# Attention: slots of probabilities turned two at a time, and the fold of the sums of squares behind the first pair, in the keys' bank

### What does this kernel compute?

```python
q = rms_norm((hidden @ Wq).reshape(B, S, 16, 128), q_norm_w)
k = rms_norm((context @ Wk).reshape(B, S_enc, 4, 128), k_norm_w)
v = (context @ Wv).reshape(B, S_enc, 4, 128)
k, v = repeat(k, 4), repeat(v, 4)
scores = einsum('bqhd,bkhd->bhqk', q, k) / sqrt(128)
out = einsum('bhqk,bkhd->bqhd', softmax(scores), v)
x = x + out.reshape(B, S, 2048) @ Wo
```

### Which lines change?

A table `TURN_AT` says which slots TensorE turns in a sub-step: slots 1 and 2 at sub-step 0, slots 3 and 4 at 2, slots 5 and 6 at 4, and slot 0 of the next head at 6; before, one slot was turned at each of the sub-steps 0 to 6. ScalarE's copies and VectorE's subtractions keep one slot for each sub-step. The fold moves from the end of sub-step 0 to behind the first pair of turns, and its output from the end of the score bank `s_ps[1]` to the end of `kT_ps`, the keys' bank; the wait for its reader moves from the fourth score piece to the first chunk of keys. On VectorE the last sum of squares and the reading of the mean squares move ahead of `output` and of the scaling of scores.

```diff
--- before.py
+++ after.py
@@ -396,6 +396,8 @@
     VALUE_AT = [{0: 0, 2: 1, 4: 2, 6: 3}, {0: 4, 2: 5, 4: 6}]
 
     SUM_AT = {3: 0, 4: 1, 5: 2, 6: 3}
+
+    TURN_AT = {0: (0, 1), 2: (2, 3), 4: (4, 5), 6: (6,)}
 
     SPLIT_AT = {(1, 2): 0, (1, 6): 1, (2, 1): 2, (2, 2): 3}
 
@@ -471,7 +473,7 @@
         kT_ps = m.psum("kT_ps", [P, 512])
         o_ps = m.psum("o_ps", [P, ROWS])
 
-        sums_ps = s_ps[1][:, PIECE:PIECE + BLOCKS]
+        sums_ps = kT_ps[:, PIECE:PIECE + BLOCKS]
 
         consts = m.sem("consts")
         w_loaded = m.sem("w_loaded")
@@ -877,6 +879,10 @@
                         dve.wait_ge(pT_hi_ready, at(b, h, off, NS, i + 1))
                         dve.tensor_tensor(pT[:rows, bank, 0:n, 1], pT_ps[bank][:rows, 0:n], pT[:rows, bank, 0:n, 0],
                                           ALU.subtract).then_inc(pT_lo_ready, 1)
+                    if norm and j == 0:
+                        mean_squares(b, h)
+                    if project and j == NS - 1:
+                        sum_squares(b, h, 2, SUM_AT[j])
                     if values and j == NS - 1:
                         output(b, h)
                     if scores and j in SCORES:
@@ -887,8 +893,6 @@
                         values_lo(b, h, VALUE_AT[h % 2][j])
                     if scores and j in SCORES:
                         scale_scores(b, h, *SCORES[j][1])
-                    if norm and j == 0:
-                        mean_squares(b, h)
                     if values and j == 1:
                         denominators(b, h)
                     if (values or norm) and j == 1:
@@ -904,7 +908,7 @@
                         dve.tensor_scalar(shift[:, q:q + 1], row_max[:, q:q + 1],
                                           rqb[:, h * QT + q:h * QT + q + 1], -1.0, ALU.mult, ALU.mult
                                           ).then_inc(shift_ready, 1)
-                    if project and j in SUM_AT:
+                    if project and j in SUM_AT and j < NS - 1:
                         sum_squares(b, h, 2, SUM_AT[j])
 
             pipeline(dve, step)
@@ -914,7 +918,7 @@
             pe.wait_ge(consts, 5 + Q32)
             pe.wait_ge(w_lo_ready, 2)
 
-            def project_keys(b, h, g):
+            def project_keys(b, h, g, norm):
 
                 hh = (h + 2) % KH
                 a, z = CHUNKS[g]
@@ -923,6 +927,9 @@
 
                 wait_from(pe, kT_raw_ready, at(b, h, 2, NC, g))
                 wait_from(pe, k_squared, at(b, h, 2, NC, g))
+                if norm and g == 0:
+
+                    pe.wait_ge(k_ms_ready, at(b, h, 1, Q32, Q32))
                 n = 0
                 for w, cs in ((wk_hi, c_hi), (wk_hi, c_lo), (wk_lo, c_hi)):
                     for c in range(C):
@@ -953,19 +960,15 @@
             def fold_sums(b, h):
 
                 pe.wait_ge(k_summed, at(b, h, 1, NC, NC))
-
-                wait_from(pe, s_copied, at(b, h, 0, NSC, 0))
                 pe.matmul(sums_ps, fold[:].rearrange("p r e -> p (r e)"), k_part[:], start=True, stop=True
                           ).then_inc(sums_ready, 1)
 
-            def score_piece(b, h, q, c, norm):
+            def score_piece(b, h, q, c):
                 n = ORDER.index((q, c))
                 a, z = CHUNKS[c]
                 pe.wait_ge(kT_lo_ready, at(b, h, 0, NC, c + 1))
                 pe.wait_ge(q_lo_ready, at(b, h, 0, 1, 1))
                 wait_from(pe, s_copied, at(b, h, 0, NSC, n - 1))
-                if norm and n == 3:
-                    pe.wait_ge(k_ms_ready, at(b, h, 1, Q32, Q32))
                 for i, (x, y) in enumerate(((q_hi, kT_hi), (q_hi, kT_lo), (q_lo, kT_hi))):
                     last = pe.matmul(s_bank(n)[:, 0:z - a], x[:, h, q * P:(q + 1) * P], y[:, h % 2, a:z],
                                      start=i == 0, stop=i == 2)
@@ -1004,12 +1007,15 @@
 
             def step(b, h, scores, values, project, norm):
                 for j in range(NS):
-                    if scores if j == NS - 1 else values:
-                        turn_probs(b, h, j)
+                    for k in TURN_AT.get(j, ()):
+                        if scores if k == NS - 1 else values:
+                            turn_probs(b, h, k)
+                    if norm and j == 0:
+                        fold_sums(b, h)
                     if scores and j in SCORES:
-                        score_piece(b, h, *SCORES[j][0], norm)
+                        score_piece(b, h, *SCORES[j][0])
                     if project and j in KEY_AT:
-                        project_keys(b, h, KEY_AT[j])
+                        project_keys(b, h, KEY_AT[j], norm)
                     if j == 0:
                         if project:
                             project_values(b, h, VALUE_AT[h % 2][j])
@@ -1020,10 +1026,8 @@
                             add_values(b, h, j)
                         if project and j in VALUE_AT[h % 2]:
                             project_values(b, h, VALUE_AT[h % 2][j])
-                    if norm and j == 0:
-                        fold_sums(b, h)
                     if scores and j in SCORES:
-                        score_piece(b, h, *SCORES[j][1], norm)
+                        score_piece(b, h, *SCORES[j][1])
 
             pipeline(pe, step)
```

### What did one profiled run look like?

How to read it: one execution, slowest core, us unless ns; L and a number is a source line. 1 busy time by engine, 2 the same in 40 slices (tenths; PEclk the granted TensorE clock), 3 DMA queues, 4 the chain that set the end, 5 groups by cost and what they waited for, 6 DMA issues and landing times. The chain is left out here.

```text
span 3611.1 us, 81938 instructions
## 1 busy us (share of the span) xinstructions
PE 3256.1 (90%) x22408; PEld 3098.8 (86%) x22408; DVE 2475.9 (69%) x6789; ACT 2078.4 (58%) x4096; POOL 1541.1 (43%) x1207
## 2 busy tenths in 40 slices
PE   7789999999999999999999999999999967773364
PEld 5579999999999999999999999999999967662353
DVE  7567777777777777777777777777777754554122
ACT  5456666666666666666666666666666642220232
POOL 1354444344444444444444444344444421455685
PEclk9889999999999999999999999999999989886787
DMA  3322222222222222222222222222222144320587
GB/s 124 124 89 80 75 74 74 81 78 75 74 82 93 76 80 74 80 78 75 74 80 78 75 74 74 80 78 75 74 82 95 58 120 104 78 51 12 144 201 192
DMA packets 248379, 314.51 MB, mean 87 GB/s; under 512 B 98432, under 2 KB 199936, under 8 KB 248064
## 3 DMA queue, kind: packets, MB, share of 16 engines
q1 hardware_dynamic: 223232, 244.41, 21.5%
q10 hardware_dynamic: 8704, 52.50, 4.1%
q0 software_dynamic: 16384, 16.89, 2.6%
HBM read 261.69 MB, written 52.05 MB: 87 GB/s over the span
## 5 line engine op out<-in xcount | busy, mean ns | idle before, releaser
L657 POOL TENSOR_TENSOR attn_kT_lo<-attn_kT_raw,attn_kT_hi 128x416 fp32r<-128x416 f32 (+1 forms) x512 | 497.7, 972 | 933.6 <-DVE attn_kT_hi L791 933.6
L878 DVE TENSOR_TENSOR attn_pT<-attn_pT 128x512 fp32r<-128x512 f32 (+1 forms) x896 | 575.9, 643 | 125.1 <-ACT attn_pT L760 112.9
L1001 PE MATMUL attn_o_ps<-attn_pT,attn_v_hi 128*128 128x256 f32 (+1 forms) x3328 | 641.5, 284 | 7.9 <-DVE attn_pT L878 2.4
L863 DVE CUSTOM_DVE_ANT_0 attn_probs<-attn_s,attn_row_b 128x416 f32<-128x416 f32 (+1 forms) x1024 | 570.7, 567 | 56.7 <-PE attn_s L970 56.4
L718 ACT ACTIVATE attn_probs<-attn_probs,attn_shift,attn_rqb 128x801 f32<-128x801 f32 (+1 forms) x512 | 537.7, 1050 | 76.0 <-DVE attn_shift L904 76.0
L1001 PEld LDWEIGHTS attn_o_ps<-attn_pT,attn_v_hi 128*128 128x128 f32 (+1 forms) x3328 | 548.8, 188 | 34.4 <-DVE attn_pT L878 25.0
L760 ACT ACTIVATE attn_pT<-attn_pT 128x512 fp32r<-128x512 f32 (+1 forms) x896 | 500.6, 559 | 127.6 <-PE attn_pT L984 123.6
L827 DVE TENSOR_TENSOR attn_v_lo<-attn_v,attn_v_hi 128x512 fp32r<-128x512 f32 (+1 forms) x448 | 292.4, 653 | 379.3 <-ACT attn_v_hi L742 379.3
L984 PE MATMUL attn_pT<-attn_ident,attn_probs 128*128 128x128 f32 (+1 forms) x3328 | 512.7, 273 | 2.1 <-ACT attn_probs L718 0.6
L742 ACT ACTIVATE attn_v_hi<-attn_v 128x512 fp32r<-128x512 f32 (+1 forms) x448 | 254.3, 568 | 392.8 <-PE attn_v L948 330.0
L1001 PE MATMUL attn_o_ps<-attn_pT,attn_v_lo 128*128 128x256 f32 (+1 forms) x1664 | 464.7, 279 | 0.0
(11 more groups left out here) (199 smaller groups left out, 6436.9 us busy)
## 6 DMA issues: line engine op xcount, KB each, us to landing
attn_row_b<-scratch_rows SPq DMA_DIRECT2D x128, 544.0 KB, 3.8
attn_row_b<-scratch_rows SPq DMA_DIRECT2D x128, 416.0 KB, 3.6
attn_c_raw<-ctxT ACTq DMA_DIRECT2D x32, 1602.0 KB, 7.5
scratch_qT<-query_qw SPq DMA_DIRECT2D x16, 1024.0 KB, 4.4
attn_q_raw<-scratch_qT SPq DMA_DIRECT2D x32, 512.0 KB, 3.3
scratch_oT<-attn_oT SPq DMA_DIRECT2D x128, 128.0 KB, 1.8
rec_oT<-scratch_oT SPq DMA_DIRECT2D x32, 512.0 KB, 6.9
scratch_rows<-attn_factors_T SPq DMA_DIRECT2D x520, 1.9 KB, 1.3
```

What stands on the lines that cost most here:

```text
L657: pool.tensor_tensor(kT_lo[:, h % 2, a:z], kT_raw[:, g % 2, 0:z - a], kT_hi[:, h % 2, a:z], ALU.subtract).then_inc(kT_lo_ready, 1)
L863: dve.tensor_tensor_reduce(out=probs[:, h % 2, q, a:z], in0=s_bank(n)[:, 0:z - a], in1=krb[:, a:z], scale=1.0, scalar=LOWEST, op0=ALU.mult ...
L878: dve.tensor_tensor(pT[:rows, bank, 0:n, 1], pT_ps[bank][:rows, 0:n], pT[:rows, bank, 0:n, 0], ALU.subtract).then_inc(pT_lo_ready, 1)
L1001: last = pe.matmul(o_ps[:], v[:n, hh // 2, t, head], pT[:n, bank, i, low], start=t == 0 and n3 == 0, stop=t == NT - 1 and n3 == 2)
```

### How long did it take before?

| | before |
|---|---|
| time, median of 3 runs | 3612.39 us (3612.02 to 3613.83) |
| the profiled execution | 3612.89 us, span 3611.1 us |
| TensorE matmul busy | 3256.1 us, 90% of the span |
| VectorE busy | 2475.9 us, 69% |
| ScalarE busy | 2078.4 us, 58% |
| GpSimd busy | 1541.1 us, 43% |
| from 300 to 2800 us: TensorE busy | 2494.80 of 2500 us, granted clock 1.00 |
| from 300 to 2800 us: VectorE, ScalarE busy | 1940.26 and 1671.62 us |

### Faster or slower?

Slower: a run takes 4.4% more time than it did.

The changed kernel took 3771.55 us (median of 4 runs, 3768.49 to 3773.93) beside 3612.72 us before (median of 4 runs too, 3612.02 to 3613.83): a ratio of 1.0439, 95% interval 1.0421 to 1.0457, or 159 us more. The prediction had 3715 us and a range up to 3750.

What follows compares the result with a forecast made beforehand. TensorE was taken as the bound, busy 2,494.8 of 2,500 us. From 3612 us, minus 42 saved, plus waits of 49, 51, 25 and 27, came 3722, set to 3715 for overlap; range 3650 to 3750.

Steps and rivals of the forecast that it cites:

- a matmul right behind turns: On TensorE, a matmul behind float32 turns or the fold costs 0.09 us more; four fewer a step save 42 us.
- The four waits: New waits of TensorE on work of VectorE and ScalarE: 49, 51, 25 and 27 us more.
- Slot 2 into an even head: Slot 2 and the fold wait for VectorE's subtraction of slot 0: 0.77 us every second step, 49 us.
- The third score piece into an odd head: Mean-square readings (0.79 us) delay the scaling that frees its bank; TensorE arrives about 0.4 us early: 25 us.
- The turns of sub-steps 2 and 4: Slot 6, turned right behind slot 5, waits for VectorE's subtraction of slot 4: 0.4 us each step, 51 us.
- The short slot: Added behind an unchanged ScalarE chain; moving its turn and saving its exit lengthen TensorE's wait: 0.2 us a step, 27 us.
- That some waits would overlap: Some of TensorE's new waits coincide, so the forecast was set at 3715 us instead of the summed 3722.
- One reading: Length of a step of one head in the attention, read as 22.4 us.
- The rival: ScalarE and VectorE empty the banks in time, leaving only saved exits: 3571 us; faster by over 0.2% given 0.12.

### Why was the prediction right in direction and too low?

The main cause of the outcome: the change moved turns and the fold on TensorE, while ScalarE and VectorE still worked one slot for each sub-step (and VectorE now read the mean squares ahead of the scores), so TensorE, which had next to no idle time, now waits for them in every step. The weight loads' waits for VectorE and ScalarE rose from 16.6 to 136.9 us between 500 and 2900 us, which makes some 145 of the 159 us over the whole loop; from start to start on TensorE the same places lost 157 us. With the pairs alone the kernel took 3728.83 us beside 3607.86, with the fold and VectorE's new order alone 3714.91.

**The step that failed: a matmul right behind turns was taken to cost 0.09 us more, so the change should save four of these a step, 42 us.** It saved nothing. The row behind the turns is 0.44 us instead of 0.35 because the last turn is still under way. Four turns with that rest take 0.435 us, 0.109 each; eight in a row run from 1510.64 to 1511.51 (the next matmul's first row at 1511.43 and 0.27 to the one behind it, where 0.19 is usual), 0.87 us, again 0.109 each. With the turns of slots 1 to 5 cut in two, the second half behind the next matmul, there are five more changes from turns to other matmuls in a step; that kernel took 3626.2 us beside 3607.86, 18 us more where a real price of 0.085 us would have made it 54. From start to start, a turned slot and the score piece behind it took 1.01 us with the turns cut in two and 1.02 us in the kernel before. The Trainium skill ("Perfetto Trace Analysis", section "Tensor Engine Instruction (MATMUL, LD_WEIGHTS)") says that a TensorE row begins where the data prefetch begins and that its end is estimated from the size of the instruction, not measured. So the length of a row is no measure of its work, and that agrees with the unchanged sum. That the size alone sets the length does not: matmuls of one size show 0.44 and 0.35 us here.

**The four waits, 152 us together, were right in the sum (157 measured), in part by luck: errors in the terms cancel.** The terms:

- Slot 2 into an even head waits for the subtraction of slot 0, the fold for its last sum behind that: predicted 49 us, measured 0.63 x 64 = 40. With only slots 1 and 2 paired and the fold left alone the kernel took 3645.05 us beside 3611.02, 34 us more.
- The third score piece into an odd head waits because the mean squares are read first: predicted 25 us, measured 0.45 x 64 = 29.
- The turns of sub-steps 2 and 4: predicted 51 us, all at slot 6. Measured 13 there (0.06 and 0.14 a step), but 45 (0.35 and 0.36) at the last score piece, 58 together. The prediction saw that a turn of 0.44 us leaves the time ahead of slot 6, and missed that the last score piece, which waits for an earlier link of the same chain of VectorE, loses that time first and takes up most of the wait. With only slots 3 and 4 paired the kernel took 3657.84 us beside 3611.02, nearly all of it there (0.35 us a step, 45 of the 47 us), though no turn waited.
- The short slot, behind an unchanged chain of ScalarE: predicted 27 us, measured (0.22 + 0.23) x 64 = 29. With only slots 5 and 6 paired the kernel took 3644.26 us beside 3611.02, 33 us more; a part of that stands ahead of the turn of slot 0, which waits for ScalarE's exponential.

**That some waits would overlap, so 3715 instead of 3722, was wrong too.** Only the last score piece and slot 6 hang on one chain, and together they cost 58 us where 51 was set. The other waits lie apart: three kernels with a single pair each lost 34, 47 and 33 us, which makes 114 of the 121 us of all pairs. Without the saving and without that rounding, 3612 + 152 = 3764 us, beside 3771.55 measured. What overlapped was counted already: the fold's wait, 1.1 us where the fold was moved without the pairs, lies mostly under that of slot 2.

One reading was wrong without consequence: a step of one head took 21.4 us before, not 22.4, and no term of the sum uses it.

**The rival, that ScalarE and VectorE would run ahead since they idle often (3571 us),** fell. Their idle time (VectorE is busy 72% of the stretch after, 78% before) lies in pieces ahead of data that others still have to make. Between 500 and 2900 us of the changed kernel, VectorE waited 395.3 us for ScalarE's high part of the values and 134.0 us for its copies of the turned slots, and ScalarE waited 321.6 and 307.5 us for the values and keys of TensorE. That another order of VectorE and ScalarE would use this time was not tried.

### What carries over to other kernels?

Take the cost of a kind of instruction from start to start over its whole group up to where the usual pace is back, and test it on a group twice as long, before calling a long row behind it a cost of switching. On an engine with no idle time, an instruction that stands between a producer and its waiting consumer is filler: moving it ahead can show up as a wait at the place that it left, even where the moved instruction itself never waits. If the order of one engine is changed in such a pipeline, count for each semaphore how much work is left between its signal's start and its wait.

### What was unexpected of the hardware?

TensorE's waits hardly show in the matmul rows: in the changed kernel these show 20.9 us of idle time ended by VectorE from 500 to 2900 us, and the weight-load rows 124.4 (60.9 + 32.1 + 31.4). A matmul that starts after such a wait also delays the next one: the third score piece's first row after its wait is followed after 0.30 us, where 0.19 is usual, and the last piece's after 0.26 instead of 0.16, so each such wait costs about 0.1 us beyond the row that ends it. The fold, two float32 rows of 52 columns in the trace, takes 0.22 us with its rest, as much as two turns of 128.
